# A new order of a tile's work on three engines in an eight-core attention stack

### Which function is being tuned?

```python
def attn_layer(x, Wqkv, qs, ksc, Wo):
    q, k, v = jnp.split(x @ Wqkv, 3, -1)          # then split into heads
    q = l2norm(q) * qs
    k = l2norm(k) * ksc
    q = q * cos * scale + rotate_half(q) * sin * scale
    k = k * cos * inv + rotate_half(k) * sin * inv
    out = local_attention(q, k, v)                # softmax over own and previous window
    return out.transpose(0, 2, 1, 3).reshape(b, n, INNER) @ Wo

def ffn_layer(x, g, bln, W1, b1, W2, b2):
    mu = x.mean(-1, keepdims=True)
    var = ((x - mu) ** 2).mean(-1, keepdims=True)
    xn = (x - mu) / jnp.sqrt(var + 1e-05) * g + bln
    a, gate = jnp.split(xn @ W1 + b1, 2, -1)
    return a * jax.nn.gelu(gate, approximate=False) @ W2 + b2

for i in range(6):
    x = attn_layer(shift_tokens(x), Wqkv[i], q_scale[i], k_scale[i], Wo[i]) + x
    x = ffn_layer(shift_tokens(x), ln_g[i], ln_b[i], W1[i], b1[i], W2[i], b2[i]) + x
```

### Which lines change?

Four sets of moves, no instruction added or removed. PE: `centred` comes before `project_v(m, 0)`, `variance` before two parts of work that stood ahead of it, `turn(m, 0)` before `down`; the wait of `up` for the normalising of the newest slot is split, so that the gate waits only for `xn` and `a_up` in addition for q's normalising (it was q's and k's). ScalarE: the first two band copies before k's squares, `centred_square` before `v_copy(m, 0)`, `rstds` before `norms(m, 1)`. VectorE: `flip` before `add_attention` and q's `normalise`, `cosines(m, 0)` before k's `sum_squares`, `scale_centred` before k's `normalise`, `maxima` before `hidden`, `shift` and then `cosines(m, 1)` after `hidden`, `finish` last.

```diff
--- before.py
+++ after.py
@@ -578,8 +578,10 @@
                 def up(n):
                     pe.wait_ge(st.ff_w[lay(n) % 2], 48 * (lay(n) // 2 + 1))
                     pe.wait_ge(xn_done, n + 1)
-                    pe.wait_ge(normed, 2 * min(n + 4, SLOTS))
                     for bank, first, done in ((gate, FF, gate_done), (a_up, 0, a_done)):
+                        if bank is a_up:
+
+                            pe.wait_ge(normed, 2 * min(n + 3, SLOTS - 1) + 1)
                         for k in range(FF):
                             mm = pe.matmul(bank[:, P * k:P * k + P], st.up[:, lay(n) % 2, first + k, :], xn[:, :],
                                            start=(k == 0), stop=True, skip_group_check=True)
@@ -601,27 +603,28 @@
                         attn_out(m - 3)
                     if head:
                         project_qk(m, 1)
+                    if tail:
+                        centred(m - 3)
+                    if head:
                         project_v(m, 0)
                     if scores:
                         score(m - 1, 0, 2)
                     if tail:
-                        centred(m - 3)
+                        variance(m - 3)
+                    if scores:
+                        score(m - 1, 2, 3)
                     if head:
                         project_v(m, 1)
-                    if scores:
-                        score(m - 1, 2, 3)
-                    if tail:
-                        variance(m - 3)
                     if scores:
                         score(m - 1, 3, PAIRS)
                     if tail:
                         up(m - 3)
                     if live(m - 2):
                         values(m - 2, 0)
+                    if head:
+                        turn(m, 0)
                     if tail:
                         down(m - 3)
-                    if head:
-                        turn(m, 0)
                     if live(m - 2):
                         values(m - 2, 1)
 
@@ -707,19 +710,21 @@
                         turned_out(m - 1, 1)
                     if head:
                         norms(m, 0)
+                    if live(m - 2):
+                        own_bands(m - 2, (0, 1))
+                    if head:
                         squares(m, 1)
+                    if tail:
+                        centred_square(m - 3)
+                    if head:
                         v_copy(m, 0)
                     if live(m - 2):
-                        own_bands(m - 2, (0, 1))
+                        own_bands(m - 2, (2,))
                     if tail:
-                        centred_square(m - 3)
-                    if live(m - 2):
-                        own_bands(m - 2, (2,))
+                        rstds(m - 3)
                     if head:
                         norms(m, 1)
                         v_copy(m, 1)
-                    if tail:
-                        rstds(m - 3)
                     if live(m - 2):
                         own_bands(m - 2, (3,))
                     if tail:
@@ -837,28 +842,28 @@
                         sums(m - 2)
                     if head:
                         sum_squares(m, 0)
+                    if live(m - 2):
+                        flip(m - 2)
                     if tail:
                         add_attention(m - 3)
                     if head:
                         normalise(m, 0)
-                    if live(m - 2):
-                        flip(m - 2)
-                    if head:
+                        cosines(m, 0)
                         sum_squares(m, 1)
-                        cosines(m, 0)
-                        normalise(m, 1)
                     if tail:
                         scale_centred(m - 3)
-                    if tail:
-                        hidden(m - 3)
                     if head:
-                        cosines(m, 1)
+                        normalise(m, 1)
                     if live(m - 1):
                         maxima(m - 1)
                     if tail:
-                        finish(m - 3)
+                        hidden(m - 3)
                     if live(m - 1):
                         shift(m - 1)
+                    if head:
+                        cosines(m, 1)
+                    if tail:
+                        finish(m - 3)
 
                 periods(period)
```

### What did one profiled run look like?

How to read it: one execution, slowest core, us unless ns; L and a number is a source line. 1 busy time by engine, 2 the same in 40 slices (tenths; PEclk the granted TensorE clock), 3 DMA queues, 4 the chain that set the end, 5 groups by cost and what they waited for, 6 DMA issues and landing times. The chain is left out here.

```text
span 665.9 us, 15909 instructions; the slowest of 8 cores (658.1 to 665.9 us)
## 1 busy us (share of the span) xinstructions
PE 538.7 (81%) x6460; PEld 380.2 (57%) x6460; DVE 457.1 (69%) x737; ACT 428.7 (64%) x755; POOL 327.8 (49%) x203
## 2 busy tenths in 40 slices
PE   3447788888899888889888889888898774687874
PEld 2114356666566766667665666666666663464533
DVE  3542777777787678787777778677685414599933
ACT  3243467868777778876787777676776444256863
POOL 0075777665666556755576655656554100133520
PEclk9676799989999889999999899888998766688757
DMA  4900000210102111210112110100100002000000
GB/s 112 308 17 1 15 5 17 88 50 18 49 17 76 46 53 50 86 48 7 53 48 89 50 52 19 33 17 19 53 17 10 9 17 72 1 0 1 0 16 29
DMA packets 15193, 27.80 MB, mean 42 GB/s; under 512 B 4112, under 2 KB 8208, under 8 KB 14352
## 3 DMA queue, kind: packets, MB, share of 16 engines
q1 hardware_dynamic: 15120, 26.79, 14.0%
HBM read 20.36 MB, written 0.13 MB: 31 GB/s over the span
## 5 line engine op out<-in xcount | busy, mean ns | idle before, releaser
L892 POOL TENSOR_TENSOR wa_qkc<-wa_qkc,wa_qks 128x1024 f32<-128x1024 f32 x48 | 114.1, 2377 | 70.6 <-DVE wa_qkc L769 70.0
L886 POOL TENSOR_TENSOR wa_qks<-wa_qkn,wa_tab_s 128x512 f32<-128x512 f32 x96 | 122.7, 1301 | 47.8 <-DVE wa_qkn L760 47.8
L896 POOL TENSOR_TENSOR wa_prob<-wa_prob,wa_srec 128x1024 f32<-128x1024 f32 x24 | 45.6, 1902 | 73.9 <-DVE wa_srec L789 73.9
L754 DVE TENSOR_REDUCE wa_ssq<-wa_sq 128x16 f32<-128x1024 f32 x48 | 57.5, 1197 | 25.6 <-ACT wa_sq L637 25.6
L667 ACT ACTIVATE wa_band<-wa_probT 32x512 f32<-32x512 f32 x96 | 59.9, 624 | 10.0 <-DVE wa_probT L796 8.2
L769 DVE TENSOR_TENSOR wa_qkc<-wa_qkn,wa_tab_c 128x1024 f32<-128x1024 f32 x48 | 65.8, 1371 | 0.1
L584 PE MATMUL wa_ps_t<-wa_xn,st_up 128*128 128x128 f32 x144 | 28.6, 350 | 42.6 <-DVE wa_xn L812 38.7
L553 PE MATMUL wa_ps_vo<-wa_band,wa_v_sb 128*64 128x128 f32 x768 | 60.4, 307 | 1.2 <-ACT wa_band L667 1.2
L819 DVE SCALAR_TENSOR_TENSOR wa_hid<-wa_ps_q,st_vec,wa_gel 128x128 f32<-128x128 f32 x72 | 20.8, 344 | 56.5 <-PE wa_ps_q L584 56.5
L497 PE MATMUL wa_ps_q<-st_qkv,XS 128*128 128x512 f32 x96 | 52.2, 671 | 4.7 <-DVE wa_eps L748 3.0
L553 PEld LDWEIGHTS wa_ps_vo<-wa_band,wa_v_sb 128*64 128x64 f32 x768 | 48.2, 155 | 9.6 <-issue 6.8
(11 more groups left out here) (182 smaller groups left out, 1166.6 us busy)
## 6 DMA issues: line engine op xcount, KB each, us to landing
st_qkv<-in_w_qkv SPq DMA_DIRECT2D x6, 1024.0 KB, 6.9
wa_band<-wa_probT SPq DMA_DIRECT2D x96, 64.0 KB, 2.0
st_qkv<-in_w_qkv SPq DMA_DIRECT2D x6, 512.0 KB, 4.6
st_o<-in_w_o SPq DMA_DIRECT2D x6, 512.0 KB, 3.7
st_up<-in_w_up SPq DMA_DIRECT2D x6, 384.0 KB, 3.4
st_down<-in_w_down SPq DMA_DIRECT2D x6, 192.0 KB, 3.2
st_gain<-in_qk_gain SPq DMA_DIRECT2D x6, 128.0 KB, 3.2
X<-in_x SPq DMA_DIRECT2D x4, 64.0 KB, 3.0
```

Of the source, the lines that this page charges most:

```text
L754: dve.tensor_reduce(ssq[:, x, :], sq[:, x], AX.X, ALU.add).then_inc(ssq_done, 1)
L886: last = pool.tensor_tensor(qks[:, x, :, to], qkn[:, x, :, src], table, ALU.mult)
L892: pool.tensor_tensor(qkc[:, x], qkc[:, x], qks[:, x], ALU.add).then_inc(rotated, 1)
L896: pool.tensor_tensor(prob[:, n % 2], prob[:, n % 2], srec[:, :].unsqueeze(2).broadcast_to([P, HEADS, 2 * W]), ALU.mult).then_inc(scaled, 1)
```

### How long did it take before?

| | |
|---|---|
| time before, median of 3 (lowest, highest) | 674.13 us (668.1, 742.34) |
| the profiled execution: time, span of its slowest core | 668.01 us, 665.9 us |
| spans of the 8 cores | 658.1 to 665.9 us |
| busy over the span: PE, DVE, ACT, POOL | 538.7, 457.1, 428.7, 327.8 us |
| mean granted TensorE clock, by core | 0.879 to 0.893 of full speed |
| first and last gate matmul of the stack | 103.7 and 553.1 us |

### Faster or slower?

The kernel now needs 6.6% less time.

The changed kernel takes 625.89 us (median of 4 runs, 625.06 to 627.17) against 671.67 us for the kernel before: a ratio of 0.9337, 95% interval 0.9278 to 0.9395. One of the four runs before took 742 us in a slower state of the chip, which comes up whatever the kernel, and is left out of the ratio; the other three took 668.1 to 674.1 us, 670.5 on average, so that the gain is 44.5 us. The prediction had 645 us, range 630 to 664. The span of the slowest core fell from 665.9 to 623.7 us, by 42.2 us.

What follows compares the result with a forecast made beforehand. PE was taken to bound the stack, busy for 399.28 of 450 us. A net 1.2 us a period, 24 x 1.2 = 29 us, taken from 674 us gave 645 us, range 630 to 664.

Steps and rivals of the forecast that it cites:

- PE no longer waits for xn: Before the gate matmuls: PE's wait for xn, 38.7 us in 21 waits, 1.82 us in the period shown, mostly goes.
- a denser PE: Clock in the stack, 0.93 before: a denser PE could be granted a lower one, eating a third of the gain.
- the ceiling of the gain: Gate waits over the whole kernel: no work is removed, so the gain can't pass 24 x 1.8 = 43 us.
- The net gain of the order: Each period of the stack: 1.2 us net expected from the new order, 24 x 1.2 = 29 us.
- What was given back: Delays from the new order on VectorE; `turn` of q waiting for `hidden` costs about 0.3 us of PE a period.
- `flip` ahead of `add_attention`: On VectorE: `add_attention` and q's normalising come about 1 us later, `shift` and exps earlier by a similar time.
- `finish` at the end: Last on VectorE: `finish` had 1.1 us to spare before the next projection in the kernel before.
- The way to end slower: VectorE's fixed order becomes the loop's chain, adding 1 us to each period, for 698 us; slower given chance 0.08.
- Why xn came late: Before the gate: xn's chain queues behind k's normalising on VectorE and k's norms and a copy on ScalarE.
- xn would be ready about when PE had done its work ahead of the gate: With the chain moved ahead, xn is ready about when PE's 11.3 us are done; most of 1.82 us goes.
- The split wait: In `up`: only `a_up` waits for q's normalising; no size of its own was given.

### Why was the prediction right in direction and wrong in size?

The prediction was that the kernel gets faster because PE no longer waits for xn. That is what happened, and by more than the range allowed: 625.9 us against 645 us forecast and 630 us at the low end.

**The main cause.** TensorE (PE) waited 1.85 us for xn, the normalised tile, ahead of the gate matmuls of each of the twenty periods looked at before the change and 0.17 us after it (38.7 and 6.9 us over the whole kernel). This gives time back twice: the wait itself is shorter, and the granted clock, 0.96 before, stays at 1.00. With the order of the kernel before and the wait filled by six matmuls that nobody reads, the clock was also 1.00. The twenty periods then took 381.9 us, where they took 396.5 us before and 362.7 us with the change. So of the 33.8 us that the change won there, 14.6 us are the clock's and 19.2 us the order's. Over the whole kernel the filled wait was worth 19.1 us (669.6 to 650.5 us), and the change 44.5 us: some 15 to 19 us are the clock's and some 25 to 30 us the shorter waits'.

**The clock: the step that failed.** The prediction said that a denser PE might be granted less clock and lose a third of the gain, and it put the ceiling of the gain at 43 us, 24 waits of 1.8 us. It was the other way round, and the ceiling was passed. In the kernel before ten of twenty periods ran 1.2 to 1.6 us over their usual 19.28 or 18.50 us, each with one stretch at the lower of the two clock levels (1.2 instead of 2.4 GHz) that began about where the wait for xn ended; with the 1.85 us of idle time filled or removed, no period did. This share was missing from the sum. With it the sum gives 645 - 19 = 626 us, and that it fits so well is in part luck: the sum started from 674 us, 3.6 us above the average of the undisturbed runs, and the order's 29 us measured 25 us by the same count.

**The net gain of the order: about the right size.** The prediction had 1.2 us net a period, 29 us in all. By the lengths of undisturbed periods it is 19.28 - 17.69 = 1.59 us in ordinary ones, 18.50 - 17.69 = 0.81 us in those of a layer's first tile, and 19.28 - 19.59 = -0.31 us in one period per layer. Counted over the twenty, against the kernel with its wait filled, it is 381.9 - 362.7 = 19.2 us, or 0.96 us a period and 23 us for 24 slots, and the periods of filling and emptying the pipeline add to it. The mechanism named for it was incomplete, as the part on xn below shows, so the size was met in part by luck.

**What was given back: named in part, placed wrongly.** The prediction left 0.6 us a period for what the new order gives back, half of it before q's turn, and named `flip` ahead of `add_attention` and `finish` at the end. In ordinary periods next to nothing is given back: the gate's wait is 1.68 us shorter and the period 1.59 us. But once per layer POOL builds the rotation tables (1.29 us twice) just ahead of the scaling of the probabilities, `flip` ends late, and with it x1:

```profile
325.80 1.29 POOL L880 TENSOR_TENSOR wa_tab_c<-st_cos_t,st_gain 128x512 f32<-128x512 f32 x1
...
327.03 1.29 POOL L882 TENSOR_TENSOR wa_tab_s<-st_sin_t,st_gain 128x512 f32<-128x512 f32 x1
...
328.26 1.91 POOL L901 TENSOR_TENSOR wa_prob<-wa_prob,wa_srec 128x1024 f32<-128x1024 f32 x1
...
330.21 1.25 DVE L801 STREAM_TRANSPOSE wa_probT<-wa_prob 128x1024 f32<-128x1024 f32 x1 [1.81 <-POOL wa_prob L901]
...
332.15 0.49 PE L572 MATMUL wa_ps_t<-wa_x,st_centre 128*128 128x128 f32 x2 [1.63 <-DVE wa_x L808]
```

That is the period of 19.59 us in the changed kernel: PE waits 1.63 us for x1, and the period is 1.90 us longer than its neighbours. The late `hidden` costs 0.49 us before q's turn in a period where values of a first tile are computed. `finish`, now last, left no more than 0.7 us of wait before a first projection. The way to end slower, a loop through VectorE that adds to each period, did not come to pass. What sets the 17.69 us was not tested. In an ordinary period, the first row below, PE is busy for 17.52 of them. In a period with the values of a layer's first tile, the second row, PE has 1.1 us less to do and the period is no shorter, so there something else bounds it:

```profile
282.20:299.90 17.70, 17.52 (x260) 12.44 (x261) 15.63 (x21) 14.86 (x27) 12.59 (x8) 1.00 0.21 61
299.91:317.60 17.69, 16.39 (x228) 11.34 (x229) 15.62 (x21) 14.72 (x27) 12.58 (x8) 1.00 0.18 38
```

VectorE's chain is the likely one: in that second period it has two sizeable gaps only, 1.60 and 0.22 us. But this is read from the trace and not shown by a run.

**Why xn came late: the reason given was half of it.** The prediction laid it to k's normalising, which VectorE did first, and to k's norms on ScalarE. The trace before bears this out for the start of the chain's end: k's normalising ends at 337.77 us, and the add that completes xn starts at 338.09 us. With its undisturbed 0.29 us it would have ended at 338.38 us. It ended at 338.62 us, 0.10 us after POOL's rotation of q, and the gate started at 338.71 us. So there were two bounds within 0.25 us of each other, and the prediction saw one. That xn would be ready about when PE had done its work ahead of the gate, once the chain's end was moved ahead of k's, is the step that failed here. With only these moves, and with the wait of `a_up` split, the kernel got slower: 682.1 against 669.6 us. The add then started 1.40 us before POOL's rotation ended, took 1.48 us instead of 0.29 us, and ended 0.09 us after the rotation. With POOL's rotation made to wait for xn in that kernel, and nothing else changed, the add took 0.29 us everywhere, the gate's wait fell from 1.88 to 0.69 us and the kernel took 640.9 us. Both bounds had to move. Holding POOL back alone in the kernel before was not tried; by its trace the add had only 0.25 us a period to gain from it. The Trainium skill, page "SBUF — State Buffer", section "Who interferes with whom", states that VectorE and GpSimd share a pair of SBUF ports, that `tensor_scalar` can run in a mode that takes this pair for the whole instruction, and that whoever issues first blocks the other. The traces agree with it: 0.29 us with POOL idle and 1.48 us in the median beside its rotation. Which mode the add ran in no trace shows.

**Why the change worked where the chain's end alone did not.** It moves the variance ahead on PE, and `flip` ahead of q's normalising on VectorE, which starts POOL's work on q later: the rotation starts 0.09 us before the gate, where it started 2.54 us before it. The add then comes while POOL still computes the sines of q, waits for these (0.71 us), and goes in before the rotation. With PE's old order alone put back, the add came 1.26 us after the rotation's start, and the kernel took 679.0 us, more than before the change and 53.1 us more than with it: the wait for xn (41.6 us in all) and the wait for v's copy (21.6 us) came back, and the clock fell to 0.97 over the twenty periods. Holding the rotation back there as well brought 13.9 of these us. How much of the gain `flip`'s place has by itself was not tried.

**The split wait.** The gate no longer waits for k's normalising. The prediction gave this no number of its own. With the old wait put back the changed kernel took 637.3 us, so it is worth 11.4 us. PE's idle time of 1.3 us a period there did not cost it the clock, which stayed at 1.00.

### What carries over to other kernels?

Where an engine waits for a short VectorE instruction, compare its duration with the shortest of its own line, and its end with the end of what POOL is running. Where the two ends meet, try the order on POOL too: here, moving the VectorE instruction earlier by itself only made it longer. A wait of PE can be worth more than its length when the granted clock dips now and then right behind it; filling the wait with unread matmuls separates the two shares in one run. A reorder that pulls a chain forward on one engine should be tried with its partners on the other engines. Here the chain's end alone, and the whole change without PE's part, each made the kernel slower than before.

### What was not expected of the hardware?

An add of 128x128 float32 from SBUF to SBUF on VectorE took 0.286 us where POOL was held back, and 1.478 us (median of 24) where POOL's 128x1024 rotation ran beside it. The cost seems to go both ways: POOL's two sine products took 2.50 us for k, and 3.54 us for q, where q's cosines (1.22 us, two SBUF inputs) started on VectorE at the same time. No run separates this second effect.

In the kernel before, PE stood idle for 1.85 us ahead of each gate, and in ten of twenty periods the granted clock fell from 2.4 to 1.2 GHz right behind that wait (mean 0.96 over the twenty). With the wait filled by matmuls, and with waits of 1.3 us or 0.69 us in its place, it stayed at 2.4 GHz throughout the twenty. With PE's old order and POOL's rotation held back the gate's wait was 0.69 us as well, but other waits were longer (25.4 us in all for v's copy), and the clock fell in three places, none of them behind a gate's wait.
